# Twenty key one-hots on ScalarE, and 26 products of zeros on TensorE, in a graph-network kernel

### What is the reference?

```python
HW = h @ W
s, t = HW @ a[:512, 0], HW @ a[512:, 0]
e = leaky_relu(s[row] + t[col], negative_slope=0.2)
m = segment_max(e, row)
ex = exp(e - m[row])
att = ex / segment_sum(ex, row)[row]
agg = segment_sum(att[:, None] * h[col], row)
out = silu(agg) @ base_w.T + einsum('nip,oip->no', b_splines(agg), spline_w)
...
agg = segment_sum(x[src], dst)              # second layer, on the normed x
h = relu((agg + x) @ W1 + b1) @ W2 + b2     # then batch norm, + x, layer norm
```

### Which lines change?

Of the chunks from 15 on, every eighth (15, 23, ... 167) has its key one-hot made by ScalarE, in two operations: the absolute difference of the column number and the key, into a new tile `off`, then relu(1 - difference). ScalarE does this when its own program is 11 chunks before the one it makes. TensorE waits for the two makers by separate semaphores. Apart from that, TensorE gets ten products of zeros (512 columns each, into a bank of PSUM that is idle then) before the first spread of the row maxima, and sixteen before the weighted products.

```diff
+KEY_FROM, KEY_EVERY, KEY_AHEAD = 15, 8, 11
...
+def shared(k):
+    return k >= KEY_FROM and k % KEY_EVERY == KEY_EVERY - 1
...
+             ("ec_half", [P, KC + 6], F16), ("off", [P, J * WIN], F16)],
...
+        IDLE_BANK = 2
...
+            def onehot_key_act(k):
+                n = sum(shared(i) for i in range(k))
+                at_least(act, fast.chunks_summed, k - NB + 1)
+                at_least(act, key_ready_act, n)
+                act.activation(off[:, :], iota[:, 0:J * WIN], ACT.Abs, bias=key[:, k:k + 1], scale=-1.0)\
+                   .then_inc(off_ready, 1)
+                act.wait_ge(off_ready, n + 1)
+                act.activation(oh_key[:, k % NB, :], off[:, :], ACT.Relu, bias=ones[0:P, 0:1], scale=-1.0)\
+                   .then_inc(key_ready_act, 1)
+
+            act.wait_ge(consts, 5)
+            act.wait_ge(table_step, 8)
             for k in range(TIMELINE + 1):
+                if k + KEY_AHEAD < KC and shared(k + KEY_AHEAD):
+                    onehot_key_act(k + KEY_AHEAD)
                 if k in BLOCK_DONE[:J - 1]:
                     take_block(BLOCK_DONE.index(k))
...
-                dve.tensor_scalar(oh_key[:, k % NB, :], iota[:, 0:J * WIN], key[:, k:k + 1], None,
-                                  ALU.is_equal).then_inc(fast.onehot_ready, 1)
+                if not shared(k):
+                    dve.tensor_scalar(oh_key[:, k % NB, :], iota[:, 0:J * WIN], key[:, k:k + 1], None,
+                                      ALU.is_equal).then_inc(fast.onehot_ready, 1)
...
             def count(k):
-                pe.wait_ge(fast.onehot_ready, k + 1)
+                made_by_act = sum(shared(i) for i in range(k + 1))
+                pe.wait_ge(fast.onehot_ready, k + 1 - made_by_act)
+                at_least(pe, key_ready_act, made_by_act)
                 pe.wait_ge(group_ready, k // GROUP + 1)
...
+            def exercise(times):
+                for _ in range(times):
+                    pe.matmul(ps[:, IDLE_BANK, :], nil[:, :], nil[:, 0:1].broadcast_to([P, 512]), start=True, stop=True)
+
+            exercise(10)
             spread_largest(0)
             pe.wait_ge(last_staged, 1)
...
+            exercise(16)
             pe.wait_ge(consts_v, 2)
             pe.wait_ge(zm_row, 1)
             for q in range(CH * J):
```

More of the change, by code:

```diff
@@ L227, in gnn_kernel @@
             [("crc", [P, J, NP], U16)])
-        (oh_src, oh_one, oh_key, oh_all, stage, iota, stage_h, iota_wide, ec_half,
+        (oh_src, oh_one, oh_key, oh_all, stage, iota, stage_h, iota_wide, ec_half, off,
          raw0, base0, raw1, base1, w1h, w1l, w2h, w2l) = region(
@@ L233, in gnn_kernel @@
              ("stage_h", [P, J, 128], F16), ("iota_wide", [P, 128, GROUP], F16),
-             ("ec_half", [P, KC + 6], F16)],
+             ("ec_half", [P, KC + 6], F16), ("off", [P, J * WIN], F16)],
             [("raw0", [128, FT, 1024], F32), ("base0", [128, FT, 128], F32),
@@ L322, in gnn_kernel @@
         group_ready = sem("group_ready")
+        off_ready = sem("off_ready")
+        key_ready_act = sem("key_ready_act")
         wide_ready = sem("wide_ready")
```

### Where does the old version spend its time?

One profiled execution on the slowest core, in us unless ns is written; L12 is line 12 of the kernel. 1 busy time (PEld: TensorE's weight loads), 2 busy tenths in 40 slices (PEclk: granted clock), 3 DMA queues, 4 the chain that ended last, 5 costly groups with the idle time before them and its releaser, 6 DMA issues.

```text
span 605.3 us, 7894 instructions
## 1 busy us (share of the span) xinstructions
PE 548.5 (91%) x2819; PEld 465.5 (77%) x2819; DVE 464.1 (77%) x887; ACT 397.8 (66%) x574; POOL 9.2 (2%) x29
## 2 busy tenths in 40 slices
PE   5778874989999999999999999999999989999992
PEld 2647763979998777777778777777788889999991
DVE  6899998687776689999998899899788372202265
ACT  1355877566676988897777888897983374335353
POOL 3000000000000000000000000000000020000000
PEclk9778996899999999999999999999999999999996
DMA  8200002500006200000000310000002200000005
GB/s 235 17 0 2 2 2 99 214 1 2 0 2 234 79 1 0 1 0 2 1 1 1 139 36 0 2 0 2 0 1 69 70 2 0 2 0 1 1 0 170
DMA packets 12429, 21.03 MB, mean 35 GB/s; under 512 B 2550, under 2 KB 5792, under 8 KB 12389
## 3 DMA queue, kind: packets, MB, share of 16 engines
q1 hardware_dynamic: 12389, 20.51, 10.8%
HBM read 17.95 MB, written 2.56 MB: 34 GB/s over the span
## 4 chain that ended last, share of the span: by engine, by line
PE 60%; DVE 27%; ACT 6%; issue 3%; DMA 2%; ACTq 0%; SPq 0%; DVEq 0%
PE ps L1742 8%; PE ps L1744 8%; PE ps L1743 8%; DVE oh_key L1091 4%; PE ps L1777 4%; PE ps L1778 4%; PE ps L1718 4%; PE ps L1720 4%; PE ps L1719 3%; DVE duo L1275 3%; PE ps L1690 3%; PE ps L1790 3%; PE ps L1792 3%; PE ps L1791 3%; DVE bl L1309 3%
## 5 line engine op out<-in xcount | busy, mean ns | idle before, releaser
L1742 PE MATMUL ps<-wh,bh 128*125 128x512 f32 x360 | 147.6, 410 | 6.3 <-DVE wl L1299 5.2
L1744 PE MATMUL ps<-wh,bl 128*125 128x512 f32 x360 | 142.2, 395 | 0.0
L1743 PE MATMUL ps<-wl,bh 128*125 128x512 f32 x360 | 141.7, 394 | 0.0
L1742 PEld LDWEIGHTS ps<-wh,bh 128*125 128x125 f32 x360 | 66.9, 186 | 27.7 <-DVE wl L1299 12.7
L1744 PEld LDWEIGHTS ps<-wh,bl 128*125 128x125 f32 x360 | 66.8, 186 | 16.8
L1743 PEld LDWEIGHTS ps<-wl,bh 128*125 128x125 f32 x360 | 67.0, 186 | 13.7
L1590 PE MATMUL ps<-oh_key,oh_src 125*128 125x230 f16 (+24 forms) x315 | 54.0, 290 | 10.8 <-DVE oh_key L1091 10.7
L1309 DVE TENSOR_TENSOR bl<-duo,bh 128x1250 fp32r<-128x1250 f32 x36 | 52.4, 1457 | 10.7 <-ACT bh L843 10.5
L1590 PEld LDWEIGHTS ps<-oh_key,oh_src 125*128 125x128 f16 x315 | 35.7, 151 | 23.0 <-DVE oh_key L1091 18.4
L843 ACT ACTIVATE bh<-duo 128x1250 fp32r<-128x1250 f32 x36 | 44.9, 1247 | 8.2 <-DVE duo L1294 7.1
L1275 DVE TENSOR_TENSOR duo<-duo,clip_b 128x1250 f32<-128x1250 f32 x32 | 46.6, 1456 | 2.7 <-ACT duo L826 2.7
(11 more groups left out here) (189 smaller groups left out, 1075.9 us busy)
## 6 DMA issues: line engine op xcount, KB each, us to landing
raw<-in_L_gnn_spline_w SPq DMA_DIRECT2D x5, 2048.0 KB, 7.9
x_f<-in_x SPq DMA_DIRECT2D x1, 2240.0 KB
out<-x_f SPq DMA_DIRECT2D x4, 448.0 KB
base<-in_L_gnn_base_w SPq DMA_DIRECT2D x6, 256.0 KB, 9.0
w_st<-in_L_gnn_W SPq DMA_DIRECT2D x1, 1024.0 KB, 6.5
w1f<-in_L_gnn_W SPq DMA_DIRECT2D x1, 1024.0 KB, 5.2
w2f<-in_L_gnn_W SPq DMA_DIRECT2D x1, 1024.0 KB, 5.3
out<-x_f SPq DMA_DIRECT2D x2, 224.0 KB
```

The lines of the kernel that those rows point to most:

```text
L1742: pe.matmul(o, high, wh[q % 2][:, :], start=start, stop=False)
L1743: pe.matmul(o, high, wl[q % 2][:, :], start=False, stop=False)
L1744: last = pe.matmul(o, low, wh[q % 2][:, :], start=False, stop=stop)
```

### How long did it take before?

| what | us |
|---|---|
| time, median of 3 (lowest, highest) | 606.13 (604.92, 606.15) |
| profiled execution: its own time | 607.12 |
| profiled execution: span | 605.3 |
| PE busy in the span | 548.5 |
| DVE busy | 464.1 |
| ACT busy | 397.8 |

### What was predicted before the run?

The prediction took VectorE to limit counting, with TensorE idle at a lowered clock before the weighted products. From 606.1 us it took 0.5 for counting and 2 for the products of zeros: 603.6 us, range 599.8 to 607.0.

### What happened to the run time?

Slower: a run takes 0.55% more time than it did.

The changed kernel took 608.56 us, the median of 7 runs (608.07 to 610.46); the kernel before took 605.18 us beside it (604.65 to 606.94). The ratio is 1.0055, with a 95% interval from 1.0042 to 1.0068: slower by 3.4 us.

What follows compares the result with a forecast made beforehand.

Steps and rivals of the forecast that it cites:

- VectorE limits counting, and a key is worth 0.229 us on it: Counting stage, about 9 to 93 us: VectorE is the limit, 15.00 of 15 us busy at 75 to 90 us.
- At most 4.6 us: Counting stage: upper bound on the time saved by taking 20 of 170 key one-hots from VectorE.
- A key costs ScalarE an estimated 1.05 us: Counting on ScalarE: two dependent operations of 380 columns, about 0.5 us each, 21 us for all keys.
- Most of VectorE's gain is given back. I put the stage at 0.5 us shorter: Counting stage: ScalarE runs late, TensorE waits for turned blocks and counts; net 0.5 us shorter, give or take 2.
- The backlog of some 4 us: ScalarE, 60 to 90 us: some 8 keys ask for 8.4 us with 4.6 free, so about 4 us late.
- The products of zeros bring about 2 us: Gap before the first weighted products: zeros fill TensorE's idle time; about 2.5 us if the clock stays up, 2 taken.
- a clock that falls before the ten: Before the spreads: if the clock has already fallen, the ten products hold the spreads up; about 1 us gain left.
- The strongest way to a slower end: ScalarE's backlog stalls counting by 4 us while ten slow products cancel the rest: 609 us; slower overall given 0.19.
- The partner named for it: Before the spreads: ten products at the slow clock, 4.4 us, longer than the gap, cancel the rest of the gain.

### Why was the prediction wrong?

The main cause of the measured outcome is the load on ScalarE. Twenty keys, two operations each, made ScalarE the limit of counting from about 50 us on; TensorE, which waits for it to take the turned blocks out of PSUM, finished its last count 3.4 us later (96.29 us against 92.93). The same 40 operations with no relief for VectorE, and with nobody reading their results, made the kernel 5.6 us slower than the same kernel without them (610.12 against 604.56 us); between the two profiled runs it is 3.6 us, with the last count 4.5 us later.

TensorE's clock is at most a small part of it. In the profiled run of the whole change the granted clock was 0.62 from 88.10 to 92.28 us, and the counts of this stretch took 4.18 us; with the keys alone it was 1.00, and the same counts took 2.78 us. The last count ended at 96.29 us in the one and at 96.38 in the other: with the faster counts TensorE waited the longer for ScalarE (2.41 against 1.71 us in front of the last counts). In the whole change ScalarE waited once for these counts, 0.64 us at 90.39 us.

**VectorE limits counting, and a key is worth 0.229 us on it: right.** With 19 keys left out and nothing put on ScalarE, the last count came 2.8 us earlier and the time fell by 2.6 us (601.92 against 604.56 us). "At most 4.6 us" held as a bound.

**A key costs ScalarE an estimated 1.05 us: near.** It measured 1.17 us, 23 us for all. One operation takes 0.61 us; the second of a key, which depends on the first, starts 0.65 us after it, and the operation behind, which doesn't depend on it, 0.52 us after the second. The Trainium skill, "ScalarE: Activation LUTs", section "Rules for kernel authors", sends relu and a few other simple operations to VectorE. For this one-hot the trace agrees, though the two engines make it in different ways: 0.229 us for the one comparison on VectorE against 1.17 us for the two operations on ScalarE.

**"Most of VectorE's gain is given back. I put the stage at 0.5 us shorter": this is the step that failed.** The backlog of some 4 us was seen, from 8.4 us of work for 4.6 us of free time, and then set against VectorE's 4.6 us, as if one were a cost and the other a gain of the same clock. They are times of two engines, and the stage ends with the later one. The trace of before had the sum; this is its stretch from 50 us to the last count, and then the same stretch after (length, then the busy us of TensorE, its weight loads, VectorE and ScalarE):

```profile
50.00:93.00 43.00, 34.41 (x316) 29.16 (x313) 41.37 (x148) 33.95 (x48) 0.00 (x0) 1.00 0.01 2
...
50.00:96.30 46.30, 34.05 (x300) 28.63 (x298) 36.98 (x126) 44.60 (x67) 0.00 (x0) 0.93 0.01 2
```

Before, ScalarE was busy 33.95 of 43 us, and the eleven keys that fall into that stretch ask for 11 times 1.17, 12.9 us more. That makes 46.8 us in 43, so about 4 us over, whatever VectorE saves (about 2.5 us over with the 1.05 us a key of the forecast). After, the stretch is 46.3 us long, and ScalarE is busy for 44.60 of them: it is full, though not by just the sum. What VectorE's relief brought came before 50 us, where ScalarE still had room: the fourth block was drained at 49.68 us instead of 51.84. Part of that is not the relief, as the same block was drained at 51.25 us with the products of zeros alone, which leave counting as it was, and at 50.74 us with ScalarE loaded and VectorE not relieved. The next five blocks took 40.7 us instead of 35.3, and there the runs agree: 40.2 us with the keys alone and with the load alone, 35.3 us with the products of zeros alone. With the keys alone the kernel lost 4.4 us (610.17 against 605.81 us), where a gain of 0.5 had been forecast.

**The products of zeros bring about 2 us: right in direction, too large.** Alone they brought 1.25 us (604.56 against 605.81 us). In the profiled run of that kernel the ten ran at a granted clock of 1.00, that is 2.4 GHz, and held the spreads up by some 0.2 us, but TensorE then waited 1.95 us for VectorE after the sixteen, and the first group of 14 weighted products met a granted clock of 0.66: 4.28 us, not 2.5. The prediction had named a clock that falls before the ten, and none that falls behind the sixteen. In the profiled run of the whole change it went the other way round: the ten met a granted clock of 0.62 (0.35 us apart, against 0.22) and held the spreads up by 1.1 us, as named, and the group got its 2.75 us. There the group ended 2.0 us earlier than with the keys alone (112.30 against 114.26 us). The length of the wait behind the sixteen does not decide what the group meets: behind 2.13 us it took 2.74 us in the run with ScalarE loaded and VectorE not relieved, behind 2.12 us it took 4.20 us in the run with the keys left out. What does stays open.

**The strongest way to a slower end was the one that happened.** ScalarE's backlog of 4 us was named with a time of 609 us; it was taken for the less likely case, by the netting above. The partner named for it, ten slow products that cancel the rest, was not needed: the backlog outweighs the gain of the zeros by itself.

### What carries over to other kernels?

When work moves from the limiting engine to a second one, add up the second engine's busy time plus the new work in the stretch where it is fullest, and compare it with the stretch: if it doesn't fit, the excess is a first estimate of the loss, and the relief of the first engine is no term of that sum. An engine that drains buffers for a third engine is a bad place for such work even where nobody waits for the result. Leaving the work out altogether, and doing it twice, are two cheap runs that price the relief and the load apart. No run put fewer keys on ScalarE, or only early ones (from 9 to 50 us it was busy 15.8 of 41 us before), so whether a smaller share would gain stays open.

### What was not expected?

Each of the forty operations on ScalarE took 0.61 us for 380 columns, nearly as long as the 0.61 to 0.63 us of the operation of 512 columns from which the prediction took its 0.5 us. That one is a copy without a bias column, and these have one. Copies of turned rounds took 0.36 us for 250 columns and 0.57 for 500; by that slope the copy of 512 columns would take an estimated 0.50 us for 380, so the 0.11 us more would go with the kind of operation and not with its size. The Trainium skill, "ScalarE: Activation LUTs", section "What ACT_TABLE_LOAD costs", gives about 280 ns plus 0.833 ns an element for an operation with a bias column; for 380 columns that is an estimate of 0.60 us, and the trace agrees with 0.61.

The times of the whole change lie in two groups, 608.07 to 608.56 us (four runs) and 609.97 to 610.46 (three), and with VectorE making all keys while ScalarE works too there is one of 607.82 and three of 610.08 to 610.20. That is about the size of what the first weighted group gains or loses with the clock (2.75 us against 4.28 and 5.0). The granted clock over the whole run goes with the two groups of the whole change: 0.977 to 0.980 in the four, 0.967 in the three. It divides the 13 runs of the kernel before that stood beside the experiments too: six have 0.975 to 0.978 and a median of 605.1 us, seven 0.964 to 0.969 and 606.2 us. All ten runs with the products of zeros alone have 0.974 or more, so their gain of 1.25 us is 0.5 us against the one group and 1.6 against the other. The loss by the change stays at over 3 us with the clock alike (608.3 us, the median of its four, against 605.1). That the first group is the reason is not shown, since only one run of each was profiled, and one of the three long runs with VectorE making all keys has 0.980.
